# Spreading prefix matrices by halves of the chunks in an eight-core recurrence and mixture-of-experts kernel, with a new searched order

## The chip, the cores and the metric

The kernel runs on the 8 cores of one Trainium2 chip, with one launch. Each core computes a quarter of one of the two sequences, alone: no core talks to another. The time is the device time of the slowest core, in microseconds (us). Engines are called by their names or by the profile's letters: TensorE (PE), VectorE (DVE), ScalarE (ACT), GpSimd (POOL).

## The reference

The input x is (2, 1024, 128). Four residual steps follow each other: a linear recurrence ("attention a"), a dense mixture of 8 experts, a second recurrence ("attention b"), and the same mixture again.

```
x = x + attn_a(layernorm(x))
x = x + ffn(layernorm(x))          # silu(x@w_gate) * (x@w_up) @ w_down, all 8 experts, weighed
x = x + attn_b(layernorm(x))
x = x + ffn(layernorm(x))

# attn_b, per token t, for 16 heads of 8 channels; wkv is an 8x8 matrix per head:
tmp = einsum('bhj,bhjk->bhk', a * kn, wkv)
wkv = d[..., None] * wkv - kn[..., None] * tmp[:, :, None, :] + v[..., None] * rk[:, :, None, :]
out = einsum('bhij,bhj->bhi', wkv, r)
```

Everything is fp32. The recurrence of attention b runs over the tokens of a sequence, so the tokens before a core's own quarter matter for it, and each core computes the state that they leave.

## The kernel before, in words

**Passes.** The tokens of a core are handled in four passes of 256: three hold tokens before its quarter (the *prefix*, passes 0, 2 and 3) and pass 1 holds its *own*. Each pass goes through the first expert mixture on TensorE as 16 groups g of three matmul steps, `gate`, `up` and `down`; groups 0 to 63 are the first mixture, 64 to 79 the second, which only the own tokens need. ScalarE applies `silu`, VectorE multiplies (`hidden`) and adds. Fields for attention b come from the `front` of each pass: a norm, a transpose (`front_T`), products (`hid_low`, `hid_kv`, `tok_low`, `tok_kv`) and, on ScalarE, `squash`, `rates` and `decays`, until `relay` and `key_norms` lay keys out in lanes and `keys_copy` puts them where the steps read them.

**Chunks and steps.** The tokens before the quarter are cut in 32 chunks (`NC`), which lie in partitions, so all chunks advance at once: eight steps for each prefix pass, each five VectorE instructions (`carry_mul`, `carry`, `cut_mul`, `cut`, `value`) and three on GpSimd (`value_mul`, `deposit_mul`, `deposit`). They leave two things per chunk: a matrix (`onward`) and what was deposited (`gathered`). The own tokens have chunks too, and their matrices are chained on TensorE and ScalarE: the *hop train*, 32 times `hop` (TensorE), `unfold` (TensorE) and `hop_copy` (ScalarE), which begins near the end of pass 3. GpSimd's `expand` lays out the matrices for eight hops at a time.

**The chain over chunks.** When the last `cut` is done, `turned` 0 transposes `onward` and `gathered`. TensorE then spreads the turned matrices over partitions (`spread` 0 to 3, one PSUM bank each, by a product with a matrix of picks), ScalarE copies the four banks to SBUF (`chain_in` 0 to 3), and VectorE chains the chunks in two halves of 16, u = 0 and u = 1, with two small instructions for each chunk (`link_mul`, `link`). The ends of the two halves are put together (`blocks`, `late_blocks`, `blocks_T`, `stitch`, `onto_own`) and feed the own tokens' readout, the output layers of attention b and the second mixture.

**The order.** Each engine runs its own list in order. The lists come from a planner in the same file: it takes a duration for each operation from the table `TIMES`, goes through a plan of the program in time, and picks the ready operation with the highest rank. The rank is the longest path behind an operation plus a bonus from the table `LEAD`, whose numbers a search has found. `WARM` is a table of *fillers*: so many 128x128 products with the identity, of no use for the result, are put on TensorE ahead of a given step, behind what stands before it and ahead of what comes after.

Of the kernel before, what the change touches and what calls it, by code (L numbers as in the profile page):

```python
# [11 lines left out]
ACT = mybir.ActivationFunctionType  # L12
# [4 lines left out]
P = 128  # L17
# [19 lines left out]
NC = 32  # L37
# [39 lines left out]
class Op:  # L77
# [14 lines left out]
TIMES = {"expand": 2.3, "hop": 0.42, ("hop", NC - 1): 0.3, "unfold": 0.37 + FILL, "hop_copy": 0.28, ("hop_copy", NC - 1): 0.5, ("turned", 1): 0.73, ("turned", 2): 0.45, "late_blocks": 0.42, "stitch": 0.45, "stitch_copy": 0.28, ("link_mul", 1): 0.3, ("link", 1): 0.295, "keys_copy": 0.6, "hidden": 0.68, ("link_mul", 0): 0.235, ("link", 0): 0.23, "deposit": 0.72, "value_mul": 0.62,  # L92
         "carry_mul": 0.42, "deposit_mul": 0.62, "add": 0.605, "cut": 0.42, "cut_mul": 0.42, "add_pool": 0.72, "carry": 0.41, "value": 0.41,
         "decays": 1.7, "squash": 1.6, "chain_in": 1.09, "w_high": 1.05, "gelu_low": 0.98, "weigh": 0.62, ("change", 0): 0.42, "change": 0.86,
         "added": 0.72, "summed": 1.02, "removed": 0.685, "exp": 0.46, "relay": 1.54, "key_norms": 1.47, "readout": 0.72, "combine": 1.19,
# [10 lines left out]
         "hid_low": 1.03, "hid_kv": 1.03, "tok_low": 1.03, "tok_kv": 1.9, "hid_own": 1.03, "tok_own": 1.46, "bonus_sum": 0.7, "spread": 1.03,  # L106
         "blocks_T": 0.3, "onto_own": 0.7, "back_turn": 0.44, "back_T": 0.44, "o_hid": 1.03, "o_out": 2.0}
for KIND in ("in", "mid", "ffn", "front", "back"):
# [14 lines left out]
        ("mid_T", 0): (14, None), ("mid_T", 1): (25, None), ("gate", 0): (2, None), ("spread", 0): (5, None), ("blocks",): (59, None),  # L123
        ("back",): (57, None), ("back_T",): (10, None), ("o_hid",): (4, None), ("o_out",): (1, None), ("ffn", 4): (8, None),
# [24 lines left out]
LEAD = {"bonus_mul": -1229, "carry": -168, "cut_mul": -2295, "decays": -2752, "deposit": -2573, "down": -4425, "experts": -1241,  # L149
        "ffn_stats": 985, "front": -1054, "gate": -368, "hid_kv": 599, "hidden": 1222, "in_norm": -676, "in_stats": -304,  # L150
        "key_norms": -3323, "mid_add": 907, "own": -2745, "own_copy": 419, "prefix": 772, "read": -590, "scaled": 713, "silu": -75,
        "tok_low": 936, "up": 2439, "weigh": 41, "weights": -1841, ("experts", 1): 759, ("experts", 3): -4873, ("front", 0): 488,
        ("front", 1): 4545, ("front", 2): -1112, ("front", 3): 173, ("front_T", 3): 1059, ("front_stats", 0): -408, ("gate", 1): -318,
# [1934 lines left out]
```

## Time and profile before

| | us |
|---|---|
| median of 3 runs (lowest, highest) | 345.84 (344.93, 346.11) |
| the profiled execution | 346.05 |
| its span on the slowest core (core 3) | 344.0 |
| spans of the eight cores | 341.0 to 344.0 |
| PE busy | 326.5 (95%) |
| DVE busy | 244.7 (71%) |
| ACT busy | 153.0 (44%) |
| POOL busy | 139.4 (41%) |

Fillers count as busy time of PE. Rows of a timeline hold the start in us, the duration in us, the engine, the line, the operation, the tiles (out<-in) and shapes; "x2" means two instructions merged, and an fp32 matmul is two of them. A bracket at a row's end is the engine's idle time before the row and what released it. Rows of a table by stretches hold the stretch, its length, then for PE, PEld (weight loads), DVE, ACT and POOL the busy us and the number of instructions, the granted TensorE clock (1.00 is 2.4 GHz, 0.50 is 1.2 GHz), the DMA share and GB/s. The row PEclk of the page holds the granted clock of 40 equal slices, in tenths (9 is full).

### The profile page before, as it was taken

What the parts mean: (1) busy time and instruction counts of PE and PEld (TensorE: products, weight loads), DVE (VectorE), ACT (ScalarE), POOL (GpSimd) and SP (SyncE); (2) the same over time, 40 slices, a digit from 0 to 9 for tenths busy, and PEclk for the clock granted to TensorE, in tenths of its full rate; (3) what the DMA queues carried; (4) which work ended last, traced back from release to release, by engine and by line L of the source; (5) the groups of instructions that cost most, each with busy time, mean ns of one, the idle gap of its engine ahead of it and who ended that gap; (6) DMA issues with size and microseconds to landing.
All of it is one profiled execution on the core that took longest, in us unless ns stands there. A gap on an engine that the chain in (4) does not pass through costs nothing. (4 is left out here: it accounts for less than half of the span.)

```text
span 344.0 us, 6748 instructions; the slowest of 8 cores (341.0 to 344.0 us)
## 1 busy us (share of the span) xinstructions
PE 326.5 (95%) x2473; PEld 313.5 (91%) x2473; DVE 244.7 (71%) x630; ACT 153.0 (44%) x283; POOL 139.4 (41%) x199
## 2 busy tenths in 40 slices
PE   8898899999999999999999999979989999789996
PEld 8688799999999999999998999869989999589996
DVE  3688867444436999899999998968973978244433
ACT  0961326325579477953277534382114020352220
POOL 3296992000111376665343369976960000100000
PEclk9999899999999999999999999695558999999999
DMA  6995000000000000000000000000000000000000
GB/s 156 320 328 209 3 0 3 3 0 2 0 2 0 2 3 0 3 0 3 0 2 0 3 1 2 0 3 0 1 2 0 0 3 2 0 2 0 2 0 17
DMA packets 3776, 9.24 MB, mean 27 GB/s; under 512 B 672, under 2 KB 1312, under 8 KB 3616
## 3 DMA queue, kind: packets, MB, share of 16 engines
q1 hardware_dynamic: 3456, 8.54, 7.8%
q8 instruction: 20, 0.33, 0.4%
q10 hardware_dynamic: 288, 0.28, 0.3%
q14 instruction: 12, 0.10, 0.1%
HBM read 8.69 MB, written 0.13 MB: 26 GB/s over the span
## 5 line engine op out<-in xcount | busy, mean ns | idle before, releaser
L1258 PE MATMUL bank<-z_hi,w_lo 128*128 128x256 f32 x320 | 99.5, 311 | 0.7 <-DVE h_buf L1679 0.4
L1258 PE MATMUL bank<-z_lo,w_hi 128*128 128x256 f32 x320 | 90.5, 283 | 0.0
L1258 PE MATMUL bank<-z_hi,w_hi 128*128 128x256 f32 x320 | 90.3, 282 | 0.0
L1258 PE MATMUL bank<-w_down,h_buf 128*128 128x128 f32 x640 | 83.6, 275 | 0.0
L1110 ACT ACTIVATE s_buf<-bank 128x512 f32<-128x512 f32 x80 | 47.5, 598 | 81.0 <-PE bank L1258 80.3
L1679 DVE TENSOR_TENSOR h_buf<-s_buf,bank 128x512 f32<-128x512 f32 x80 | 54.6, 682 | 37.7 <-PE bank L1258 31.8
L1258 PEld LDWEIGHTS bank<-w_down,h_buf 128*128 128x128 f32 x640 | 77.7, 191 | 0.0
L1258 PEld LDWEIGHTS bank<-z_hi,w_lo 128*128 128x128 f32 x320 | 61.3, 192 | 1.7 <-issue 0.6
L1258 PEld LDWEIGHTS bank<-z_hi,w_hi 128*128 128x128 f32 x320 | 61.4, 192 | 0.3
L1258 PEld LDWEIGHTS bank<-z_lo,w_hi 128*128 128x128 f32 x320 | 60.8, 190 | 0.0
L1258 PE MATMUL bank<-ident 128*128 128x128 f32 x430 | 55.3, 290 | 1.6 <-POOL early L921 1.6
L1258 PEld LDWEIGHTS bank<-ident 128*128 128x128 f32 x430 | 53.6, 205 | 2.2 <-POOL early L921 1.6
L1687 DVE SCALAR_TENSOR_TENSOR x<-bank,cw,x 128x128 f32<-128x128 f32 x56 | 17.0, 345 | 11.4 <-PE bank L1258 11.1
L1258 PE MATMUL bank<-slides,early 128*128 128x136 f32 x62 | 20.1, 418 | 2.5 <-ACT slides L1210 1.9
L977 POOL TENSOR_TENSOR early_w<-onward,lanes 128x256 f32<-128x256 f32 x24 | 17.6, 735 | 5.9 <-DVE onward L1830 4.9
L1210 ACT ACTIVATE slides<-bank 128x136 f32<-128x136 f32 x31 | 8.7, 281 | 23.1 <-PE bank L1258 23.1
L986 POOL TENSOR_TENSOR normed_in<-early_w,lanes 128x256 f32<-128x256 f32 x23 | 15.0, 653 | 5.9 <-DVE early_w L1819 5.9
L966 POOL TENSOR_TENSOR x<-x,y_weighed 128x256 f32<-128x256 f32 x12 | 9.6, 799 | 18.8 <-ACT y_weighed L1120 18.8
L991 POOL TENSOR_TENSOR gathered<-gathered,normed_in 128x256 f32<-128x256 f32 x23 | 16.8, 729 | 0.5
L1258 PEld LDWEIGHTS bank<-slides,early 128*128 128x128 f32 x62 | 13.6, 267 | 3.6 <-ACT slides L1210 2.2
L947 POOL TENSOR_SCALAR var_eps_back<-moments_back 128x2 f32<-128x2 f32 x1 | 0.2, 217 | 36.5 <-DVE moments_back L1531 36.5
L1258 PEld LDWEIGHTS bank<-fold_rows,slides 128*128 128x128 f32 x64 | 14.6, 274 | 0.3 <-ACT slides L1210 0.2
(239 smaller groups left out, 520.9 us busy)
## 6 DMA issues: line engine op xcount, KB each, us to landing
ring<-in_gate_up SPq DMA_DIRECT2D x4, 512.0 KB, 8.6
w_down<-in_down SPq DMA_DIRECT2D x8, 256.0 KB, 10.9
pack<-in_pack SPq DMA_DIRECT2D x1, 1164.5 KB, 17.8
lanes<-in_gate_up SPq DMA_DIRECT2D x2, 512.0 KB, 11.8
x<-in_x SPq DMA_DIRECT2D x4, 128.0 KB, 4.8
fields<-in_gate_up SPq DMA_DIRECT2D x1, 512.0 KB, 14.0
work<-in_gate_up SPq DMA_DIRECT2D x1, 512.0 KB, 15.8
keep<-in_mask SPq DMA_DIRECT2D x1, 384.0 KB, 18.0
```

The lines of the kernel that those rows point to most:

```text
L947: step.inc(pool.tensor_scalar(var_eps[kind][:, b, :], moments[kind][:, b, :, 1], eps, None, ALU.add))
L966: pool.tensor_tensor(dst, dst, y_weighed[:, weighed(eg) % 2, :], ALU.add).then_inc(S["add_pool"], 1)
L977: pool.tensor_tensor(carried_prod[:, 1], by_row(onward[:]), over_rows(lane(PREFIX[k], VS + STEPS - 1 - n), N), ALU.mult).then_inc(S["value ...
L986: pool.tensor_tensor(by_row(to), over_columns(carried[:, n % 2, 1], N), over_rows(lane(PREFIX[k], RK + step_at), N), ALU.mult).then_inc(S[ ...
L991: pool.tensor_tensor(gathered[:], gathered[:], outer[:, n % 2], ALU.add).then_inc(S["deposit"], 1)
L1110: act.activation(s_buf[:, g % 2, :], bank("gate", g)[:], ACT.Silu).then_inc(S["silu"], 1)
L1210: act.activation(slide(c + 1), hop_bank(c), ACT.Copy).then_inc(S["hop_copy"], 1)
L1258: return pe.matmul(dst, lhs, rhs, start=start, stop=stop, **kw)
L1679: dve.tensor_tensor(h_buf[:, g % 4, :], s_buf[:, g % 2, :], bank("up", g)[:], ALU.mult).then_inc(S["hidden"], 1)
L1687: ins = dve.scalar_tensor_tensor(out=dst[:, i, :], in0=tile(bank("y", eg), i), scalar=cw[:, p % 2, i, e:e + 1], in1=dst[:, i, :], op0=ALU. ...
```

## The change

It has four parts.

- The four spreads are cut another way. Before, piece n held two of the eight columns for all 32 chunks, with two products of 256 columns. Now piece n holds four columns for half of the chunks (n // 2 is the half), with four products of 128 columns. Links of the first half need pieces 0 and 1, links of the second half pieces 2 and 3.
- Piece 1 is copied by VectorE (`piece_in`), the other three by ScalarE.
- `turned` 0 transposes `onward` alone and waits only for the last `cut`. `gathered` is turned by a new operation, `turned` 3, which waits for the last deposit; the links wait for it.
- Some durations in `TIMES`, the fillers in `WARM` and all of `LEAD` are new, so the order is new on every engine.

```diff
-TIMES = {"expand": 2.3, "hop": 0.42, ("hop", NC - 1): 0.3, "unfold": 0.37 + FILL, ...
+TIMES = {"piece_in": 0.95, ("turned", 0): 0.42, ("turned", 3): 0.68, "expand": 2.94, "hop": 0.46, ("hop", NC - 1): 0.3, "unfold": 0.42 + FILL, ...
...
-        ("mid_T", 0): (14, None), ("mid_T", 1): (25, None), ("gate", 0): (2, None), ("spread", 0): (5, None), ("blocks",): (59, None),
-        ("back",): (57, None), ("back_T",): (10, None), ("o_hid",): (4, None), ("o_out",): (1, None), ("ffn", 4): (8, None),
+        ("mid_T", 0): (11, None), ("mid_T", 1): (27, None), ("gate", 0): (2, None), ("spread", 0): (20, None), ("blocks",): (57, None),
+        ("back",): (57, None), ("back_T",): (6, None), ("o_hid",): (2, None), ("o_out",): (1, None), ("ffn", 4): (12, None),
...
-    op("dve", "turned", (2,), ("hop_copy", NC - 2), ("turned", 1))
+def piece_in(n):
+    return ("piece_in",) if n == 1 else ("chain_in", n)
...
-    op("dve", "turned", (0,), ("cut",) + END_OF_PREFIX, gathered_by(*END_OF_PREFIX))
+    op("dve", "turned", (0,), ("cut",) + END_OF_PREFIX, ("turned", 1))
+    op("dve", "turned", (3,), gathered_by(*END_OF_PREFIX))
+    op("dve", "turned", (2,), ("hop_copy", NC - 2))
     for n in range(4):
-        op("pe", "spread", (n,), ("turned", 0), ("picks",), takes=[(("spread", n), ("chain_in", n))])
-        op("act", "chain_in", (n,), ("spread", n))
+        op("pe", "spread", (n,), ("turned", 0), ("picks",), takes=[(("spread", n), piece_in(n))])
+        op("dve" if n == 1 else "act", piece_in(n)[0], piece_in(n)[1:], ("spread", n))
...
-                mm(dst[:, 0:TOK], pick[:, 2 * n, :], fin_T)
-                mm(dst[:, TOK:2 * TOK], pick[:, 2 * n + 1, :], fin_T).then_inc(S["spread"], 1)
+                for j in range(N // 2):
+                    ins = mm(dst[:, P * j:P * (j + 1)], pick[:, N // 2 * (n % 2) + j, :], fin_T.rearrange("p (i c) -> p i c", c=NC)[:, :, HALF * (n // 2):HALF * (n // 2 + 1)])
+                ins.then_inc(S["spread"], 1)
...
+            def piece_in_one():
+                dve.wait_ge(*done("spread", 1))
+                dve.tensor_copy(piece(1), bank("spread", 1)[:].rearrange("p (j i c) -> p j i c", j=N // 2, i=N)).then_inc(S["piece_in"], 1)
...
-                    dve.wait_ge(*done("chain_in", 3))
-                    dve.wait_ge(*done("turned", 0))
+                    dve.wait_ge(*done("chain_in", 2 * u))
+                    dve.wait_ge(*done(*piece_in(2 * u + 1)))
+                    dve.wait_ge(*done("turned", 3))
```

How the order moves is shown at three places. The first is TensorE from the last `down` of pass 3 (`w_down,h_buf`) on, and again from the last hops (`slides,early` is a hop, `fold_rows` and `work,ident` are its unfold) through the fillers (`ident`) to the spread (`early_w,pick`) and `blocks_T` (line 1464, then 1474). Before:

```order
L1258 MATMUL bank<-slides,early 128x136
L1258 MATMUL bank<-w_down,h_buf 128x128 x4
L1258 MATMUL bank<-fold_rows,slides 128x8
L1258 MATMUL bank<-work,ident 128x8
L1258 MATMUL bank<-slides,early 128x136
L1258 MATMUL bank<-fold_rows,slides 128x8 x2
L1258 MATMUL bank<-ident 128x128 x5
L1258 MATMUL bank<-early_w,pick 128x256 x8
L1258 MATMUL bank<-ident 128x128 x59
L1464 MATMUL bank<-ident,early_w 128x128
```

And now:

```order
L1267 MATMUL bank<-w_down,h_buf 128x128 x4
L1267 MATMUL bank<-slides,early 128x136
L1267 MATMUL bank<-fold_rows,slides 128x8
L1267 MATMUL bank<-work,ident 128x8
L1267 MATMUL bank<-slides,early 128x136
L1267 MATMUL bank<-fold_rows,slides 128x8 x2
L1267 MATMUL bank<-ident 128x128 x20
L1267 MATMUL bank<-early_w,pick 128x128 x16
L1267 MATMUL bank<-ident 128x128 x57
L1474 MATMUL bank<-ident,early_w 128x128
```

Hop 2 has moved from ahead of the last `down` to behind it; ahead of the spread stand 20 fillers in place of 5, and behind it 57 in place of 59.

The second place is ScalarE from the front of the last pass to the copies of the spread. `slides` is a hop copy, the three rows on `removal` and `sig` are `squash`, `rate` begins `rates`, `cum` begins `decays`, `keys_near` is the keys' copy and the four (three) copies to `early` are `chain_in`. Before:

```order
L1210 ACTIVATE slides<-bank 128x136
L1162 ACTIVATE removal<-bank,cols 128x256
L1164 ACTIVATE removal<-removal 128x256
L1166 ACTIVATE sig<-removal,one 128x8x32
L1170 ACTIVATE rate<-bank,halves 128x256
L1210 ACTIVATE slides<-bank 128x136 x6
L1205 ACTIVATE keys_near<-lanes 128x512
L1210 ACTIVATE slides<-bank 128x136 x12
L1213 ACTIVATE own_moves<-bank 128x16x8 x2
L1221 ACTIVATE early<-bank 128x2x8x32 x4
```

And now:

```order
L1172 ACTIVATE removal<-bank,cols 128x256
L1174 ACTIVATE removal<-removal 128x256
L1176 ACTIVATE sig<-removal,one 128x8x32
L1220 ACTIVATE slides<-bank 128x136
L1180 ACTIVATE rate<-bank,halves 128x256
L1220 ACTIVATE slides<-bank 128x136 x7
L1215 ACTIVATE keys_near<-lanes 128x512
L1220 ACTIVATE slides<-bank 128x136 x11
L1223 ACTIVATE own_moves<-bank 128x16x8 x2
L1231 ACTIVATE early<-bank 128x4x8x16 x3
```

Hop copy 11 has moved behind `squash`, and hop copy 19 ahead of the keys' copy.

The third place is VectorE at the end of the prefix steps. `onward` out of `cut_prod` is `cut`, the row on `cut_prod` is `cut_mul`, the transposes are `turned`, `state` and `late_state` are the links of the two halves. Before:

```order
L1819 TENSOR_REDUCE early_w<-early_w 128x32
L1892 STREAM_TRANSPOSE early<-slides 128x256
L1824 TENSOR_TENSOR cut_prod<-early_w,keys_near 128x256
L1830 TENSOR_TENSOR onward<-onward,cut_prod 128x4x8x8
L1896 STREAM_TRANSPOSE early_w<-onward 128x256
L1898 STREAM_TRANSPOSE early<-gathered 128x8x32
L1918 TENSOR_TENSOR early_w<-early,state 128x72
L1915 TENSOR_TENSOR early_w<-early,late_state 128x144
L1926 TENSOR_REDUCE state<-early_w 128x8
L1924 TENSOR_REDUCE late_state<-early_w 128x2x8
```

And now:

```order
L1834 TENSOR_TENSOR cut_prod<-early_w,keys_near 128x256
L1829 TENSOR_REDUCE early_w<-early_w 128x32
L1840 TENSOR_TENSOR onward<-onward,cut_prod 128x4x8x8
L1902 STREAM_TRANSPOSE early_w<-onward 128x256
L1908 STREAM_TRANSPOSE early<-gathered 128x8x32
L1905 STREAM_TRANSPOSE early<-slides 128x256
L1912 COPY early<-bank 128x4x8x16
L1933 TENSOR_TENSOR early_w<-early,state 128x72
L1941 TENSOR_REDUCE state<-early_w 128x8
L1930 TENSOR_TENSOR early_w<-early,late_state 128x144
L1933 TENSOR_TENSOR early_w<-early,state 128x72
L1939 TENSOR_REDUCE late_state<-early_w 128x2x8
```

`turned` 2 has moved behind the other two, the copy of piece 1 stands ahead of the links, and one pair of links of the first half ahead of the first of the second.

## Rows read from the trace of the kernel before

**Rows 1.** The page: granted clock by slice, one group (count | busy, mean ns).

```profile
PEclk9999899999999999999999999695558999999999
...
L1679 DVE TENSOR_TENSOR h_buf<-s_buf,bank 128x512 f32<-128x512 f32 x80 | 54.6, 682 | 37.7 <-PE bank L1258 31.8
```

**Rows 2.** Busy time by stretch: the expert passes, the last prefix steps.

```profile
39.10:212.30 173.20, 172.05 (x1415) 169.27 (x1415) 134.52 (x327) 99.72 (x175) 75.86 (x109) 0.99 0.01 1
...
237.40:256.30 18.90, 17.48 (x79) 16.99 (x78) 17.20 (x43) 4.37 (x15) 15.34 (x23) 0.50 0.00 0
```

**Rows 3.** Timeline of VectorE from the last steps to the blocks.

```profile
253.35 0.62 DVE L1892 STREAM_TRANSPOSE early<-slides 128x256 f32<-128x256 f32 x1
...
254.33 0.42 DVE L1830 TENSOR_TENSOR onward<-onward,cut_prod 128x256 f32<-128x256 f32 x1
255.16 0.45 DVE L1896 STREAM_TRANSPOSE early_w<-onward 128x256 f32<-128x256 f32 x1 [0.41 <-POOL gathered L991]
255.64 0.64 DVE L1898 STREAM_TRANSPOSE early<-gathered 128x256 f32<-128x256 f32 x1
263.26 0.23 DVE L1918 TENSOR_TENSOR early_w<-early,state 128x72 f32<-128x72 f32 x1 [6.99 <-ACT early L1221]
...
274.58 0.28 DVE L1939 TENSOR_TENSOR early_w<-head_ones,state 128x128 f32<-128x128 f32 x1
```

**Rows 4.** Timeline of TensorE: fillers, spread, fillers, `blocks_T`.

```profile
253.00 2.48 PE L1258 MATMUL bank<-ident 128*128 128x128 f32 x10
256.33 5.70 PE L1258 MATMUL bank<-early_w,pick 128*128 128x256 f32 x16 [0.85 <-DVE early L1898]
261.86 13.34 PE L1258 MATMUL bank<-ident 128*128 128x128 f32 x118
275.04 0.27 PE L1464 MATMUL bank<-ident,early_w 128*128 128x128 f32 x1
```

**Rows 5.** Timeline of ScalarE: hop copies, the keys' copy, the pieces.

```profile
214.76 0.28 ACT L1210 ACTIVATE slides<-bank 128x136 f32<-128x136 f32 x1 [0.59 <-PE bank L1258]
...
237.43 0.60 ACT L1205 ACTIVATE keys_near<-lanes 128x512 f32<-128x512 f32 x1 [1.24 <-DVE lanes L1754]
237.97 0.27 ACT L1210 ACTIVATE slides<-bank 128x136 f32<-128x136 f32 x1
...
252.21 0.28 ACT L1210 ACTIVATE slides<-bank 128x136 f32<-128x136 f32 x1 [1.02 <-PE bank L1258]
...
258.44 1.09 ACT L1221 ACTIVATE early<-bank 128x512 f32<-128x512 f32 x1 [4.81 <-PE bank L1258]
260.15 3.08 ACT L1221 ACTIVATE early<-bank 128x512 f32<-128x512 f32 x3 [0.62 <-PE bank L1258]
```

**Rows 6.** Busy time by stretch: around the spread, and near the first `gate`.

```profile
256.30:260.30 4.00, 3.97 (x9) 3.19 (x10) 0.00 (x0) 1.24 (x2) 0.00 (x0) 0.50 0.02 4
260.30:261.80 1.50, 1.50 (x8) 1.31 (x7) 0.00 (x0) 1.50 (x2) 0.00 (x0) 0.98 0.00 0
...
38.40:41.80 3.40, 3.32 (x16) 3.05 (x16) 3.10 (x18) 2.31 (x4) 3.26 (x15) 0.51 0.03 7
```

**Rows 7.** Timeline of TensorE: hops 0 and 2, `front_T` 3 and its products.

```profile
206.34 0.50 PE L1258 MATMUL bank<-slides,early 128*128 128x136 f32 x2 [0.44 <-POOL early L1018]
...
211.00 0.40 PE L1258 MATMUL bank<-slides,early 128*128 128x136 f32 x2
...
218.60 0.67 PE L1278 MATMUL bank<-ident,normed_front 128*128 128x128 f32 x2
...
220.23 3.25 PE L1258 MATMUL bank<-zb,pack 128*128 128x256 f32 x8
```

**Rows 8.** Timeline of ScalarE: `squash` of pass 3 begins.

```profile
226.25 0.47 ACT L1162 ACTIVATE removal<-bank,cols 128x256 f32<-128x256 f32 x1
```

**Rows 9.** Timeline of TensorE: `mid_T` 0, and `ffn_T` 0.

```profile
27.23 0.44 PE L1320 MATMUL bank<-ident,early 128*128 128x128 f32 x2 [1.51 <-DVE early L1627]
...
36.28 0.44 PE L1278 MATMUL bank<-ident,normed_ffn 128*128 128x128 f32 x2 [0.72 <-DVE normed_ffn L1559]
```

More of the change, by code:

```diff
@@ L147 @@
 LOAD = 1.38
[L149 to L153, printed above, removed]
-        ("gate", 4): 1845, ("hid_low", 0): 192, ("hidden", 2): 1604, ("hidden", 3): 4798, ("hops", 2): -1734, ("key_norms", 1): -1247,
[3 rows of a table removed]
-        ("op", "silu", 25): 1431, ("op", "tok_low", 0): -1031, ("op", "tok_low", 2): -1002, ("op", "wo_copy"): -3997, ("prefix", 1): -1184,
-        ("restart", 1): 1911, ("rk", 2): -1653, ("silu", 1): -435, ("silu", 3): 308, ("tok_low", 2): -93, ("tokens", 1): -2786,
-        ("up", 4): -868, ("value", 1): 699, ("weigh", 1): 893}
+LEAD = {"change": -2868, "decays": -8292, "deposit_mul": 290, "down": -4518, "experts": -3125, "ffn_rstd": -1244, "front": -350,
+        "gate": -2110, "hid_own": -872, "kh": -1055, "mid_out": -657, "own": -1547, "own_front": 428, "prefix": -5284, "tok_kv": 1779,
+        "tok_low": 765, "tokens": 418, "unmix": 2673, "up": -125, "weights": -3435, ("combine", 0): -1390, ("cut_mul", 0): 695,
+        ("deposit", 1): -3812, ("experts", 2): -3684, ("experts", 3): -2839, ("gate", 0): -1292, ("gate", 2): -1593, ("gate", 3): -573,
+        ("gate", 4): 707, ("hid_kv", 1): 490, ("hidden", 0): -461, ("hidden", 3): 1617, ("mid_add", 2): -4196, ("op", "add", 1): 284,
[4 rows of a table added]
+        ("op", "value", 1, 7): -1973, ("op", "weigh", 26): 548, ("op", "wo_copy"): -4544, ("prefix", 1): 2627, ("read", 3): -2929,
+        ("value", 1): 1047}
 GROUPS = {"front": ["front_stats", "front_rstd", "front_norm", "front_T", "front_z", "hid_low", "gelu_low", "hid_kv", "gelu_kv", "tok_low", "tok_kv", "squash",
@@ L1220, in chain_in @@
                 act.wait_ge(*done("spread", n))
-                act.activation(chain[:, :, :, 2 * n:2 * n + 2].rearrange("p c i j -> p j i c"),
-                               bank("spread", n)[:].rearrange("p (j i c) -> p j i c", j=2, i=N), ACT.Copy).then_inc(S["chain_in"], 1)
+                act.activation(piece(n), bank("spread", n)[:].rearrange("p (j i c) -> p j i c", j=N // 2, i=N), ACT.Copy).then_inc(S["chain_in"], 1)
             def blocks_copy():
@@ L1889, in turned @@
                     dve.transpose(own_T.rearrange("p w x -> p (w x)"), fin.rearrange("p w x -> p (w x)")).then_inc(S["turned"], 1)
+                elif u == 0:
+                    dve.wait_ge(*done("cut", *END_OF_PREFIX))
+                    dve.transpose(fin_T, onward[:]).then_inc(S["turned"], 1)
                 elif u == 2:
@@ L1893, in turned @@
                 else:
-                    dve.wait_ge(*done("cut", *END_OF_PREFIX))
                     dve.wait_ge(*done(*gathered_by(*END_OF_PREFIX)))
-                    step.inc(dve.transpose(fin_T, onward[:]))
-                    step.wait()
                     dve.transpose(chain[:, :, :, N].rearrange("p c i -> p i c"), gathered[:].rearrange("p (i k) -> p i k", i=N)).then_inc(S["turned"], 1)
+            def piece_in_one():
+                dve.wait_ge(*done("spread", 1))
+                dve.tensor_copy(piece(1), bank("spread", 1)[:].rearrange("p (j i c) -> p j i c", j=N // 2, i=N)).then_inc(S["piece_in"], 1)
             def chain_start():
```

13 lines of the change are left out of this document (8 added, 5 removed), and 7 rows, old and new, of the table LEAD.

## The prediction

> **What bounds the kernel now.** I looked first at the busy shares by stretch, then at the waits of the stretch where TensorE is not full, then at the rows around the changed lines. Between 39.1 and 212.3 us TensorE is busy for 172.05 of 173.2 us [rows 2]: there it is the bound, and no order of the work can give back more than the 1.15 us that is left. From 212.3 us to the last expert pass it is a chain of small steps that sets the time: the hop train and the front of the last pass, the last eight prefix steps on VectorE, the two transposes, the spread, the links. In this stretch the granted clock is half for long pieces: the slices show 5 where only hops run [rows 1], and 237.4 to 256.3 us has a mean of 0.50 [rows 2].
>
> The end of that chain reads so. The last `cut` is followed by an idle 0.41 us for GpSimd's last deposit, then the two transposes end at 256.28 [rows 3]. TensorE has done its five fillers from 253.00 on, idles 0.85 us, and spreads in 5.70 us [rows 4]. ScalarE takes the first piece at 258.44 and the other three in a row until 263.23 [rows 5]. VectorE, which waited 6.99 us for that, links from 263.26 to 274.58 [rows 3]. TensorE's 59 fillers end just when the blocks are ready, and `blocks_T` starts at 275.04 [rows 4].
>
> **What the change gives, part by part.** (1) `turned` of `onward` no longer waits for the last deposit and stands ahead of the other two transposes: the 0.41 us of waiting and the 0.64 us of the second transpose leave the path, 1.05 us. (2) `turned 2` took 0.62 us between the last `value` and `cut_mul` [rows 3], and now stands behind `cut`: some 0.55 us. If nothing else moved, the spread could start 1.6 us earlier. (3) The spread is 16 products of 128 columns in place of 8 of 256. A filler is the same instruction, 128 columns of fp32: 59 of them took 13.34 us [rows 4], 0.226 us each at full clock; so the spread costs 16 × 0.226 = 3.6 us at full clock, twice that at half. The columns are as many as before, so the split itself costs nothing that the rows show. (4) One piece goes to VectorE. Its copy is not in the trace; the nearest rows are the 0.68 us of the 128x512 product out of a bank [rows 1] and the 1.09 us of ScalarE's piece [rows 5]. It lies beside ScalarE's third piece, so I take nothing for it; without that cover it would cost the whole 0.68 to 1.09 us. (5) The links of the first half may begin two pieces earlier, but in VectorE's queue the first `link_mul` of the second half stands third. So only one pair, and at the end the last `link` of the late half, leave the path: 3 of 64 instructions, 3/64 × 11.32 = 0.5 us.
>
> **What it moves.** The new search changes the fillers ahead of the spread from 5 to 20, and here the gain is lost. They are behind the last hop in TensorE's queue, and the spread is behind them. How early is the last hop? Its copies are held in order on ScalarE around the keys' copy: `hop_copy` 19 now stands ahead of it. The keys' copy starts the last eight steps: from its end at 238.03 to that of the last `cut` at 254.75 are 16.7 us [rows 5, 3], without (2) 16.1. From the end of `hop_copy` 19, 238.24 [rows 5], to the first filler, 253.00, are 14.8 us, with 1.30 us a hop (0.28 and 1.02 of waiting) at half clock against 0.87 at full [rows 5]. From the end of `hop_copy` 19 the new order runs a copy of keys (0.60), the eight steps (16.1, and some 0.3 more in the first, below) and one transpose (0.45): 17.5 us. So between the last hop and the turned matrix lie 17.5 − 14.8 = some 2.7 us. Twenty fillers take 4.5 us at full clock and 9.0 at half. They can't fit.
>
> Where does the last hop lie? The last `down` of pass 3 now has one hop less ahead of it (some 0.3 of its 0.40 us) and the first hop, behind `gate` 63, no longer waits 0.44 us for GpSimd [rows 7]: −0.7 us. Hop 2 now comes behind that `down`; hop 8 is then reached about 0.5 us sooner than before, and `front_T` 3 goes ahead of `unfold` 8, about 1.0 us earlier than its 218.60 [rows 7]. Of that, an unfold between the two products of the front takes 0.7 us back (they took 3.25 us together [rows 7]), so `squash` begins about 0.2 us before its 226.25 [rows 8]. `hop_copy` 11 now stands behind `squash`, which puts some 0.27 us ahead of the rates, and `decays` stays about where it is. Hop 13 and the train follow: `hop_copy` 19 ends near 237.8, 0.4 us earlier than 238.24 [rows 5]. The keys' copy, behind it, comes 0.4 us later than now; GpSimd's `value_mul`, behind the last of the expansions, and one `value` more in the first step add about 0.3. So the gain of (2) is eaten here: the last `cut` ends near 254.85, the transpose near 255.35.
>
> Then the sum, on TensorE: fillers from 252.6 on. The granted clock rose 4.0 us after the spread had begun without a gap (0.50 until 260.3, then 0.98 [rows 6]). I take 4.0 us. The Trainium skill (TensorE: Matmul & The Clock Gate, "What's actually happening") calls half rate the default that sustained activity lifts; the trace agrees, and by it the fillers start at half rate too. In 4.0 us go 4.0/0.452 = 8.8 fillers, the other 11.2 take 2.5 us: end 259.1. Spread at full clock, 3.6 us: 262.7, where it ended at 261.86. Fifty-seven fillers at 0.226: 275.6, where `blocks_T` began at 275.04. The links: last spread at 262.9, the last piece 1.03 us behind it, links from 264.0 on, 10.8 us, blocks at 274.8 and done by 275.1: just hidden by the fillers. So **+0.6 us** at `blocks_T`. Behind it the 57 fillers of `back` are as before and the other counts (10 to 6, 4 to 2, 8 to 12) lie in waits. The last expert pass has the same products; its new order puts the first `down` one product earlier, which its hidden values allow. The profiled execution took 346.05 us, 0.21 over the median of the three runs; 346.05 + 0.6 = 346.65, and for the median 346.4. I write **346.5 us**, 0.2% over the median, which is within the 0.3% (1.0 us) that a measurement of this kernel can tell from no change.
>
> Bounds of this unknown: with nothing of the fillers at half clock they take 4.5 us, end at 257.1, and `blocks_T` comes at 273.6, −1.4 us. If it rises as late as 7.3 us after them (the fillers of before began at 253.0, and it rose at 260.3 [rows 4, 6]), they take 8.2 us and it is +2.3.
>
> **Rivals.** *A, the fillers fit.* If the hops of the last stretch ran at full clock, 0.43 us less each for 12 of them, the last would be done 5.2 us earlier, 7.9 us ahead of the transpose, and 20 fillers at full clock lie in the wait. Then the spread begins at 255.4 at full clock, ends at 259.0, the last piece at 260.2, the links at 271.0, and `blocks_T` is set by the fillers at 271.9: −3.1 us, 342.8 us. For it: fillers are there to lift the clock. Against it: the slices show half clock in the hop train wherever nothing denser runs [rows 1], and its instructions are the same. 0.17.
> *B, the clock rises late or not at all ahead of the spread.* Then 20 fillers take 9.0 us: 261.6, `blocks_T` at 278.1, +3.1 us: 349.0. It decides from a rise later than some 5 us after the last hop. 0.14.
> *C, a second cold stretch at the start.* Ahead of `mid_T` 0 stand 11 fillers in place of 14, so TensorE's gap of 1.51 us there [rows 9] grows to 2.2. The clock fell once near this place, 38.4 to 41.8 us at 0.51 [rows 6], after gaps of half as much. If it falls during the 27 fillers that follow, 3.4 us at half clock delay them by 1.5 us; 0.72 us of that lie in the wait for the normed tokens behind them [rows 9]: +0.8, 347.3 us. 0.12.
> *D, the new order gives more.* If the 1.15 us that TensorE idles in the expert passes goes [rows 2], and the train keeps the 1.0 us that `front_T` 3 gains, then −2.1 us: 344.4. VectorE is busy for 134.5 of the 173.2 us there [rows 2], so a worse fit is as well possible; that is in the forecast's own width. 0.12.
>
> **How the numbers follow.** Forecast 0.45, own range 345.4 to 347.4; A 0.17, B 0.14, C 0.12, D 0.12. Faster by over 0.3% (under 344.8): A and most of D: 0.26. Slower (over 346.9): B, most of C, a tenth of the forecast's width and a bit: 0.32. The rest, 0.42, within. The range leaves out most of A below and the outer half of B above: 344.0 to 348.8.
>
> **What would show it.** In the profile after: 20 fillers that begin at the end of the last hop and end three or more us after the first transpose; TensorE with no idle ahead of the spread, where it had 0.85; the spread at about 3.6 us, all at full clock; VectorE waiting 6 us or more ahead of its links still; `blocks_T` straight behind the fillers. If the spread begins less than 0.3 us after the transpose, the fillers fit and A is right. If the keys' copy comes more than 1 us away from 237.4, my reading of the front is wrong.

## The result and the profile after

The changed kernel takes **349.18 us** (4 executions, 348.66 to 349.44) against 345.79 of the kernel before on the same chip (344.93 to 346.11). The ratio is **1.010, interval 1.0079 to 1.0122**: slower by 3.4 us, 0.4 us above the range of the prediction. The profiled execution took 349.26 us, and its slowest core is core 5.

The cores of the changed kernel, with span and mean granted clock, come in two groups:

```profile
core 0: 344.6 us, clock 0.946
core 1: 346.7 us, clock 0.936
core 2: 346.3 us, clock 0.936
core 3: 346.0 us, clock 0.936
core 4: 344.3 us, clock 0.945
core 5: 347.1 us, clock 0.931
```

Cores 6 and 7 read like core 0. Four cores are some 2 us longer than the others, at a lower clock, and they decide the time. The page's slices of the granted clock (core 5), against the same row of [rows 1], show where:

```profile
PEclk9998999999999999999999998585569999699999
```

The low slices from the 25th to the 30th are the front and the hop train, as before. The 8 in the 4th is a half-clock stretch at 26.3 to 29.7 us, the one of rival C. The 6 in the 35th, 295 to 304 us, is new. By stretches on core 5 (columns as in [rows 2]):

```profile
39.10:210.40 171.30, 170.95 (x1409) 167.44 (x1409) 134.03 (x325) 96.05 (x170) 75.30 (x107) 1.00 0.01 1
231.10:258.40 27.30, 27.12 (x125) 26.97 (x125) 22.30 (x55) 5.52 (x20) 20.68 (x28) 0.50 0.00 1
258.40:296.00 37.60, 34.80 (x301) 33.75 (x300) 27.50 (x93) 5.74 (x8) 0.93 (x2) 1.00 0.00 1
296.00:302.80 6.80, 6.18 (x21) 4.42 (x22) 1.30 (x6) 2.42 (x4) 0.00 (x0) 0.50 0.00 0
```

The expert passes are as full as before. The clock is half from 231.1 to 258.4 us, and again for 6.8 us from 296.0 on; before, that slice of [rows 1] is at 9.

The same places as [rows 3 to 5], on core 5. TensorE:

```profile
252.43 7.56 PE L1267 MATMUL bank<-ident 128*128 128x128 f32 x40
259.83 3.74 PE L1267 MATMUL bank<-early_w,pick 128*128 128x128 f32 x32
263.40 12.89 PE L1267 MATMUL bank<-ident 128*128 128x128 f32 x114
276.13 0.27 PE L1474 MATMUL bank<-ident,early_w 128*128 128x128 f32 x1
```

VectorE:

```profile
254.32 0.45 DVE L1902 STREAM_TRANSPOSE early_w<-onward 128x256 f32<-128x256 f32 x1
255.50 0.64 DVE L1908 STREAM_TRANSPOSE early<-gathered 128x256 f32<-128x256 f32 x1 [0.73 <-POOL gathered L1001]
...
261.82 1.09 DVE L1912 COPY early<-bank 128x512 f32<-128x512 f32 x1 [5.27 <-PE bank L1267]
...
264.82 0.31 DVE L1930 TENSOR_TENSOR early_w<-early,late_state 128x144 f32<-128x144 f32 x1 [1.33 <-ACT early L1231]
...
275.65 0.28 DVE L1954 TENSOR_TENSOR early_w<-head_ones,state 128x128 f32<-128x128 f32 x1
```

ScalarE:

```profile
225.35 0.46 ACT L1172 ACTIVATE removal<-bank,cols 128x256 f32<-128x256 f32 x1
...
237.46 0.59 ACT L1215 ACTIVATE keys_near<-lanes 128x512 f32<-128x512 f32 x1
```

The fillers begin at the end of the last hop, and the spread behind them begins 5.06 us after the end of the transposition. It runs in 3.74 us at full clock. The piece on VectorE takes 1.09 us, and the links of the late half wait 1.33 us more for the others. From there to the blocks are 10.83 us, and the 57 fillers end as the blocks are ready.

Where the 3.2 us between the two slowest cores (343.95 us on core 3 before, 347.13 us on core 5) come from, each from the starts and ends of these instructions in the two traces:

| stretch | before | after | difference |
|---|---|---|---|
| start to first `gate` | 39.14 | 38.48 | −0.66 |
| to the end of the last `down` of pass 3 | 173.2 | 171.9 | −1.2 |
| to the start of the keys' copy | 25.13 | 27.04 | +1.9 |
| to the end of the first transposition (of before: its first half) | 18.17 | 17.31 | −0.86 |
| to the start of the spread | 0.73 | 5.06 | +4.33 |
| the spread | 5.70 | 3.74 | −1.96 |
| to `blocks_T` | 13.01 | 12.57 | −0.44 |
| to `onto_own` | 1.49 | 1.61 | +0.12 |
| to the first `gate` of the last pass | 27.29 | 29.17 | +1.88 |
| to the end | 40.1 | 40.2 | +0.1 |

The second row is [rows 6]: core 3 before ran at half clock from 38.4 to 41.8 us, and the other seven cores of that kernel did not (171.9 to 172.1 us there). The last big term, +1.88, is the stretch at 296 us. TensorE there, on core 5:

```profile
294.68 0.44 PE L1287 MATMUL bank<-ident,normed_front 128*128 128x128 f32 x2 [1.47 <-DVE normed_front L1569]
294.95 0.61 PE L1267 MATMUL bank<-ident 128*128 128x128 f32 x4
296.28 2.20 PE L1267 MATMUL bank<-early_w,pack 128*128 128x256 f32 x4 [0.72 <-DVE early_w L2010]
298.42 0.80 PE L1267 MATMUL bank<-ident 128*128 128x128 f32 x2
299.55 2.08 PE L1267 MATMUL bank<-pack,hid 128*128 128x128 f32 x8 [0.34 <-ACT hid L1250]
```

And on core 0, where the first two waits are the same and the clock stays up:

```profile
294.00 0.44 PE L1287 MATMUL bank<-ident,normed_front 128*128 128x128 f32 x2 [1.47 <-DVE normed_front L1569]
...
295.61 1.24 PE L1267 MATMUL bank<-early_w,pack 128*128 128x256 f32 x4 [0.72 <-DVE early_w L2010]
...
297.92 1.16 PE L1267 MATMUL bank<-pack,hid 128*128 128x128 f32 x8 [0.64 <-ACT hid L1250]
```

Before, with 10 and 4 fillers in these places, the first two waits were 0.57 and 0.28 us (core 3):

```profile
293.46 0.44 PE L1278 MATMUL bank<-ident,normed_front 128*128 128x128 f32 x2 [0.57 <-DVE normed_front L1559]
...
295.07 1.24 PE L1258 MATMUL bank<-early_w,pack 128*128 128x256 f32 x4 [0.28 <-DVE early_w L1995]
```

### The profile page after: what moved, and what is told of

Its sections match the earlier page's. It is cut to its first block and busy times, and to the rows that moved or that the text cites. A ratio compares the mean times of both kernels' runs of the same rounds, so it can differ in the third digit from the quotient of the medians.

```text
span 347.1 us, 6821 instructions; the slowest of 8 cores (344.3 to 347.1 us)
## 1 busy us (share of the span) xinstructions
PE 332.7 (96%) x2509; PEld 320.4 (92%) x2509; DVE 244.3 (70%) x631; ACT 149.3 (43%) x280; POOL 140.1 (40%) x199
## 5 line engine op out<-in xcount | busy, mean ns | idle before, releaser
L1267 PE MATMUL bank<-z_hi,w_lo 128*128 128x256 f32 x320 | 97.9, 306 | 0.4 <-issue 0.2
L1267 PE MATMUL bank<-ident 128*128 128x128 f32 x450 | 60.0, 297 | 1.6 <-POOL early L931 1.6
L1267 PEld LDWEIGHTS bank<-ident 128*128 128x128 f32 x450 | 58.6, 213 | 2.5 <-POOL early L931 1.6
L1267 PE MATMUL bank<-slides,early 128*128 128x136 f32 x62 | 21.1, 437 | 1.4 <-ACT slides L1220 1.2
L987 POOL TENSOR_TENSOR early_w<-onward,lanes 128x256 f32<-128x256 f32 x24 | 17.4, 726 | 11.2 <-DVE onward L1809 9.1
L1267 PEld LDWEIGHTS bank<-slides,early 128*128 128x128 f32 x62 | 14.3, 281 | 2.3 <-ACT slides L1220 1.4
L980 POOL TENSOR_TENSOR z_lo<-z_f,z_hi 128x256 fp32r<-128x256 f32 x5 | 3.6, 729 | 29.2 <-ACT z_f L1105 29.2
```

The costliest lines, as they stand in the source:

```text
L980: pool.tensor_tensor(z_lo[:, p % 2, :], z_f[:], z_hi[:, p % 2, :].bitcast(F32), ALU.subtract).then_inc(S["ffn_low"], 1)
L987: pool.tensor_tensor(carried_prod[:, 1], by_row(onward[:]), over_rows(lane(PREFIX[k], VS + STEPS - 1 - n), N), ALU.mult).then_inc(S["value ...
L1267: return pe.matmul(dst, lhs, rhs, start=start, stop=stop, **kw)
```

## The experiments

Ratios are to executions of the kernel before on the same chip. Filler counts were changed behind the planner, so that the order of all other instructions stands. "Restore products" in the expectations are `onto_own`, the "back transposes" are `back_T`, and the "hidden product of the output gate" is `o_hid`. The *tail* is what TensorE does from `onto_own` to the first products of the last expert pass. Its fillers are given as three counts, ahead of `back_T`, of `o_hid` and of the fourth FFN transposes: 10, 4 and 8 before, 6, 2 and 12 (the *thin tail*) in the changed kernel.

**The tail's fillers put back.**

```diff
-("back_T",): (6, None), ("o_hid",): (2, None)
+("back_T",): (10, None), ("o_hid",): (4, None)
```

> The changed kernel with the fillers of the tail alone put back: 10 ahead of the back transposes (6 in the change) and 4 ahead of the hidden product of the output gate (2 in the change); instruction order and all else as changed. Theory (the thinner fillers let the granted clock fall to half for some 7 us behind the links, which the trace of the changed kernel shows on cores 1, 2, 3 and 5, and not on the other four): the half-clock stretch at 295 to 303 us is gone on every core, the time from the first restore product to the first product of the last expert pass is 27.3 us on all cores instead of 29.2 on four of them, and the kernel takes 347.2 to 347.5 us, 1.8 us less than the changed one. Rival, as I had predicted (these fillers lie in waits and count for nothing): 349.2 us, the half-clock stretch stays or comes from something else, the order of the last stretch say.

Measured: 1.0046 (1.0029 to 1.0063), 348.06 us, so 0.55% or 1.9 us less than the changed kernel. TensorE of its slowest core, core 3:

```profile
294.90 0.44 PE L1288 MATMUL bank<-ident,normed_front 128*128 128x128 f32 x2 [0.57 <-DVE normed_front L1570]
...
296.51 1.24 PE L1268 MATMUL bank<-early_w,pack 128*128 128x256 f32 x4 [0.28 <-DVE early_w L2011]
```

The clock stays at 1.00 there on all eight cores, and `onto_own` to the last pass is 27.3 us on each. The theory holds; what I had costed at nothing costs 1.9 us on the cores that decide.

**Five fillers at the spread.**

```diff
-("spread", 0): (20, None)
+("spread", 0): (5, None)
```

> The changed kernel with 5 fillers ahead of the spread in place of 20, all else as changed. Theory (20 fillers do not fit between the last hop and the turned matrix and hold the spread 4.0 to 5.1 us behind it): the spread begins within 0.3 us of the first transpose. It then starts 4 us earlier but at half clock, so that it takes up to 7 us instead of 3.76, and the 57 fillers behind it, part of them at half clock too, set the start of the transposition of the blocks: 0.5 to 1.5 us sooner than in the changed kernel, 347.7 to 348.7 us. Rival (the fillers buy back in clock all that they cost): within 0.3 us of the changed kernel, 349.2 us, or slower, up to 350.5 us, if without them the clock rises later than 4 us after the spread has begun.

Measured: 0.998 (0.9959 to 1.0002), 345.72 us: 1.2%, some 4.1 us, less than the changed kernel, nearly three times the most that I expected. TensorE of core 2, and its clock at the spread:

```profile
252.65 2.48 PE L1268 MATMUL bank<-ident 128*128 128x128 f32 x10
255.05 4.68 PE L1268 MATMUL bank<-early_w,pick 128*128 128x128 f32 x32
259.57 12.89 PE L1268 MATMUL bank<-ident 128*128 128x128 f32 x114
```

```profile
252.70:256.80 4.10, 4.10 (x19) 3.88 (x19) 3.24 (x8) 0.45 (x2) 2.88 (x5) 0.50 0.02 4
256.80:259.80 3.00, 3.00 (x29) 3.00 (x29) 1.55 (x3) 2.03 (x3) 0.00 (x0) 0.99 0.00 0
```

The spread starts 0.05 us behind the transposition. The clock rises 3.5 to 5.9 us after the last hop, as with 20 fillers (3.8 to 6.1 us): in this order the 15 more do not raise it sooner. So the spread takes 4.4 to 5.5 us, not the 7 I had feared, and ends 3.3 to 3.4 us sooner on cores whose clock rises alike (transposition to the spread's end: 4.5 in place of 7.9 us, 5.5 in place of 8.8). The profiled execution has no half-clock stretch in the tail either, though the thin tail is in it. It is one of the fastest of twelve (344.15 us, of 343.94 to 347.75), so whether the others have none, and with it what makes up the rest of the 4.1 us, is not shown.

**All old counts in the new order, and the new code with the old tables.** The first sets the seven changed filler counts as before; the second has the new code, and `TIMES`, `WARM` and `LEAD` of the kernel before, with durations for the new operations added:

```diff
+("mid_T", 0): (14, None), ("mid_T", 1): (25, None), ("spread", 0): (5, None), ("blocks",): (59, None), ("back_T",): (10, None), ("o_hid",): (4, None), ("ffn", 4): (8, None)
...
-LEAD = {"change": -2868, "decays": -8292, "deposit_mul": 290, "down": -4518, ...
+LEAD = {"bonus_mul": -1229, "carry": -168, "cut_mul": -2295, "decays": -2752, ...
```

> The changed kernel, its code and its order of instructions, with every filler count as before (14 and 25 ahead of the middle transposes, 5 and 59 around the spread, 10 and 4 in the tail, 8 ahead of the fourth FFN transposes). Theory (the loss is in the counts: 1.9 us in the tail, some 0.5 to 1 at the spread, up to 0.8 at the start on some cores): 345.3 to 346.5 us, about the time of the kernel before. Rival (the new order of instructions around the hops and the front of the last pass costs by itself, the keys' copy coming 0.8 us later than I forecast): 347.0 us or more.

> The new code of the spread (transposition without the wait, halves of the chunks, one piece on VectorE, the new places of the three turns) planned with the old tables of durations, leads and filler counts: the change of the data flow alone. Theory (the code gains the 1.05 us of the unwaited transposition and some 0.5 of the moved second turn and the links, and costs nothing): 344.3 to 345.0 us, 0.8 to 1.5 us faster than the kernel before, with the spread started straight behind the first transpose and no half-clock stretch in the tail. Rival 1 (the 59 fillers behind the spread, not the links, set the transposition of the blocks, so that a spread of 5.7 us which starts 1.5 us earlier is all that comes through, or less if the clock rises later): 345.0 to 345.8 us, no measurable change. Rival 2 (the sixteen narrow products or the piece on VectorE cost more than the old form): over 346.5 us.

Measured: 0.9988 (0.9977 to 0.9999) and 0.9967 (0.9955 to 0.9979). The new code alone is a gain of 0.33%, 1.1 us; the new order then takes perhaps 0.2% of it (the two intervals touch, so this is not clear of noise), and the new counts cost 1.1%. In the run of the code alone the gain is as large as I expected, but by luck: counted from the keys' copy the spread ended some 2 us sooner, and 1.4 us of it were given back later, by a stretch that the theory had excluded. Its core 5:

```profile
256.70:301.40 44.70, 40.90 (x339) 38.47 (x338) 29.51 (x100) 8.91 (x14) 2.46 (x5) 1.00 0.00 1
301.40:304.80 3.40, 3.19 (x16) 3.22 (x16) 1.46 (x10) 2.66 (x6) 0.11 (x1) 0.51 0.00 0
```

All eight cores have such a stretch, which lengthens the last expert pass from some 40.2 us to between 41.4 and 41.7 us. Here 8 fillers stood ahead of the fourth FFN transposes, where the changed kernel has 12.

**Twenty fillers, and the thin tail, in the kernel before,** one in each run.

```diff
-("spread", 0): (5, None)
+("spread", 0): (20, None)
...
-("back_T",): (10, None), ("o_hid",): (4, None), ("ffn", 4): (8, None)
+("back_T",): (6, None), ("o_hid",): (2, None), ("ffn", 4): (12, None)
```

> The kernel before, with 20 fillers ahead of the spread in place of 5 and nothing else of the change. Theory (20 fillers do not fit behind the last hop, and the granted clock rises when it does, some 4 to 5 us after the last hop, whether fillers or the spread run then): TensorE goes from the fillers into the spread without idling, the spread begins 2.5 to 4 us later than in the kernel before but runs at full clock, 3.6 to 3.8 us in place of 5.6, and the blocks are transposed 1 to 2 us later: 347.3 to 348.3 us against 346.3 of the kernel before. Rival (in the old order, with its later transposed matrix, 20 fillers lift the clock for the spread and cost nothing): within 0.5 us of the kernel before.

> The kernel before, with the fillers of the tail of the change (6 in place of 10 ahead of the back transposes, 2 in place of 4 ahead of the hidden product of the output gate, 12 in place of 8 ahead of the fourth FFN transposes) and nothing else of it. Theory (the thinner first two let the clock fall on some of the cores, whatever stands ahead): a half-clock stretch between 293 and 303 us on some cores, on which the restore products to the first product of the last expert pass take 29.2 us in place of 27.3; the kernel takes 1 to 2 us more than before, 347.3 to 348.3 us. Rival (the fall needs the other order or the later links of the changed kernel): no such stretch on any core, the time as before within 0.5 us.

Measured: 1.0072 (1.0057 to 1.0087) for the 20 fillers. They do delay the spread, by 3.0 us, and shorten it to 3.62 us, so that `blocks_T` comes some 1 us later; the other 1.4 us are again a half-clock stretch in the last pass. In this order the 20 fillers do raise the clock sooner, 3.8 to 4.1 us behind the first filler where it took 7.2 to 8.7 us with five, so the part of my theory by which it rises when it does fell. With five, TensorE idled 0.85 us between the fillers and the spread [rows 4]. Core 1:

```profile
252.41 6.61 PE L1259 MATMUL bank<-ident 128*128 128x128 f32 x40
258.85 3.62 PE L1259 MATMUL bank<-early_w,pick 128*128 128x256 f32 x16
```

```profile
304.20:307.60 3.40, 3.26 (x15) 3.29 (x16) 1.45 (x10) 2.73 (x6) 0.04 (x1) 0.50 0.02 5
```

The thin tail alone: 1.0013 (1.0003 to 1.0023), and no half-clock stretch in the tail of any core. Here my theory fell: the same thin tail costs some 0.1% in the kernel before, and from `onto_own` to the last pass it is 27.3 us on every core, as without it. Core 6, its slowest:

```profile
285.00:303.00 18.00, 14.21 (x111) 12.35 (x110) 8.24 (x23) 3.76 (x7) 2.20 (x5) 1.00 0.00 1
```

**Which count, and under what condition.** Each tail count put back alone, and the kernel before with 20 fillers and the thin tail together:

```diff
+("back_T",): (10, None)
...
+("o_hid",): (4, None)
...
+("spread", 0): (20, None), ("back_T",): (6, None), ("o_hid",): (2, None), ("ffn", 4): (12, None)
```

> The changed kernel with 10 fillers ahead of the back transposes in place of 6, and the 2 ahead of the hidden product of the output gate left. Theory (what matters is TensorE's idle 1.47 us ahead of the back transposes, which 10 fillers shorten to 0.57 us): no half-clock stretch in the tail, 347.2 to 348.2 us as with both counts put back. Rival (the idle 0.72 us ahead of the hidden product counts as much, so that both counts are needed): the stretch at 295 to 303 us stays on some cores, 348.8 to 349.5 us.

> The changed kernel with 4 fillers ahead of the hidden product of the output gate in place of 2, and the 6 ahead of the back transposes left: the other half of the run that put both back. Theory (the idle 1.47 us ahead of the back transposes decides): the half-clock stretch stays on some cores, 348.8 to 349.5 us. Rival (the hidden product's gap decides): no such stretch, 347.2 to 348.2 us.

> The kernel before with 20 fillers ahead of the spread and the thin tail of the change (6, 2 and 12), in its old code and order. Theory (the thin tail lets the clock fall only where the earlier rise of the clock ahead of a fast spread has moved the core's clock against its work, as 20 fillers do): a half-clock stretch between 293 and 306 us on some cores, on which the restore products to the last pass take 29.2 us, and 348.3 to 349.5 us. Rival (the new order or the new code is needed for the fall): no such stretch; 12 fillers ahead of the fourth FFN transposes also take away the fall at 303 to 308 us that the old order showed with 20 fillers, and the kernel takes 346.8 to 347.4 us.

Measured: 1.0049 (1.0032 to 1.0066), 1.0039 (1.0025 to 1.0053) and 1.0047 (1.0029 to 1.0064). Either count alone takes the stretch away on every core; my theory that the longer wait decides fell. The third has no such stretch either, so 20 fillers are not the missing condition, and with 12 fillers ahead of the FFN transposes the one at 304 us is gone too. What separates the cores is where the work stands against the last rise of the clock. From the traces' records of the granted clock, the time from that rise to the start of `onto_own`:

| fillers ahead of `back_T`, `o_hid`, FFN | kernels | time since the rise, us | cores that fall in the tail |
|---|---|---|---|
| 6, 2, 12 | changed kernel; with 14 and 25 (below) | 19.3 to 19.4 | 7 of 7 |
| 6, 2, 12 | the same, and 5 fillers, and two runs on the kernel before | 16.1 to 17.4, or 19.5 to 20.8 | 0 of 33 |
| one or both put back | three runs above | 19.2 to 19.6 (five cores 19.3 to 19.4) | 0 of 9 |
| 10, 4, 8 | kernel before | 15.5 to 16.3 | 0 of 8 |
| 10, 4, 8 | code alone; old counts in the new order | 17.2 to 17.8 (two cores 16.5) | 12 of 14 (0 of 2) |
| 10, 4, 8 | before with 20 fillers | 20.6 to 20.7 | 8 of 8 |
| 10, 4, 12 | two fits, and the old front order (below) | 16.0 to 17.5 | 0 of 24 |

The falls with 10, 4 and 8 fillers lie behind the FFN transposes, at the first products of the last expert pass. So a thin place is harmless or costs 1.4 to 1.9 us, and which of the two goes with the time since the clock last rose; a few more fillers made it harmless at the same times. No run set that time by itself, so that it decides is read from these rows and not shown by an experiment.

**The start (rival C).**

```diff
-("mid_T", 0): (11, None), ("mid_T", 1): (27, None)
+("mid_T", 0): (14, None), ("mid_T", 1): (25, None)
```

> The changed kernel with 14 and 25 fillers at the two middle transposes in place of 11 and 27, all else as changed. Theory (11 let the clock fall at 26 to 31 us on five of the eight cores, my rival C, but the slowest cores of the changed kernel are set by the tail): no half-clock stretch at 26 to 31 us on any core, the first product of the expert passes some 0.5 us earlier on those cores; the kernel, whose slowest cores also fall in the tail, takes 348.2 to 349.0 us, at most 1 us less than the changed kernel. Rival (that stretch is a main part of the loss): 347.8 us or less.

Measured: 1.0089 (1.006 to 1.0119), 349.21 us: no gain. The changed kernel fell to half clock at 26 to 31 us on five cores, here on none of the eight, but cores that fell in the tail still decide. That stretch costs next to nothing: in the changed kernel `mid_T` 0 to the first `gate` takes 12.1 to 12.2 us on the five cores and 11.9 to 12.1 on the other three, so the 0.5 us that I expected to gain are not there. Core 3:

```profile
26.30:31.40 5.10, 5.10 (x48) 5.10 (x48) 3.63 (x14) 1.06 (x1) 3.95 (x5) 1.00 0.83 289
295.20:302.00 6.80, 6.09 (x21) 4.32 (x22) 1.30 (x5) 2.43 (x4) 0.00 (x0) 0.50 0.00 0
```

**The order of the front.** On the first fit of the next paragraph, the changed kernel with other filler counts: the keys' copy back ahead of `hop_copy` 19, and then the old order of hops 8 to 11, the hidden products and the `squash` as well.

```diff
-("hop_copy", 19), ("keys_copy", 3)
+("keys_copy", 3), ("hop_copy", 19)
...
-("exp_table",), ("squash", 3), ("hop_copy", 11)
+("exp_table",), ("hop_copy", 11), ("squash", 3)
```

> The best fit of the changed kernel's counts (5 fillers ahead of the spread, 10 and 4 in the tail, 14 and 25 at the start) with one copy more in its old place: the keys' copy of the last pass ahead of hop copy 19 on ScalarE, where the kernel before has it. Theory (behind that copy the keys wait for a train of hops at half clock, and the last eight steps with them): the first transpose ends 0.5 to 0.8 us earlier, counted from the end of the last down product of pass 3, and the kernel takes 343.2 to 343.5 us against 343.9 of that fit. Rival (the hop train is what is late at the end, and 0.6 us of keys' copy ahead of hop copy 19 delay it): the spread begins no earlier, 343.9 us or 0.3 more.

> As the run with the keys' copy in its old place, and in addition the front of the last pass in the old order: hop copy 11 ahead of the squash on ScalarE, and the hops, unfolds and hidden products 8 to 11 on TensorE as in the kernel before. Theory (an unfold between the two hidden products and the squash ahead of a hop copy make the squash some 0.7 us later, 8.8 us behind the transposition of the last normed tokens in place of 7.6 to 8.2): the squash comes 0.5 to 0.8 us earlier against the end of the last down product, and the kernel takes 342.7 to 343.2 us. Rival (what the squash gains the hop train loses, since hop 12 comes later): the time of the run with the keys' copy alone, within 0.3 us.

Measured: 0.994 (0.9916 to 0.9964) for the first, as the fit's 0.994. The gain that I expected, 0.4 to 0.7 us, is smaller than the 0.8 us to either side that this interval leaves, and there is no trace to read, so the first stays open. The second: 1.0025 (1.0003 to 1.0048), worse than the fit by 0.85%. Its theory and its rival both fell: the `squash` comes 14.2 to 14.5 us behind the last `down` on seven cores, where it came after 14.2 to 15.2 in the fit, and on six cores the keys' copy comes 13.7 us or more behind the `squash`, in place of 11.9 to 12.4. These pieces of the old order, put into the new one, do not carry the old time over.

**Two fits.** The changed kernel with counts that fit, and the new code with the old tables:

```diff
+("mid_T", 0): (14, None), ("mid_T", 1): (25, None), ("spread", 0): (5, None), ("back_T",): (10, None), ("o_hid",): (4, None)
...
+("spread", 0): (3, None), ("ffn", 4): (12, None)
```

> The changed kernel, its order of instructions kept, with the counts that the runs so far speak for: 5 fillers ahead of the spread, 10 and 4 in the tail, 12 kept ahead of the fourth FFN transposes, and 14 and 25 at the start as before. Theory (fillers that do not fit delay, fillers that are too few let the clock fall, and nothing else in the change costs much): the spread starts with the first transpose, no half-clock stretch behind 260 us and none at 26 to 31 us on any core, 343.5 to 344.7 us, faster than the kernel before by 0.5 to 0.8%. Rival (the stretches come anywhere, the counts only move them): another half-clock stretch on most cores, 345 us or more.

> The new code of the spread planned with the old tables, as in the run of the change of the data flow alone, with 3 fillers ahead of the spread in place of 5 and 12 ahead of the fourth FFN transposes in place of 8. Theory (in that run all eight cores had a half-clock stretch at 299 to 305 us, which made the last expert pass 41.5 us long in place of 40.1, and the last of the 5 fillers ended 0.5 us behind the transposed matrix): the spread starts within 0.1 us of the transpose, the stretch is gone, the last pass takes 40.1 us, and the kernel 343.2 to 344.0 us, faster than the kernel before by 0.7 to 0.9%. Rival (the half-clock stretch moves to another place in the tail, or 3 fillers let the clock rise later): 345 us, as that run.

Measured: **0.994** (0.9923 to 0.9956) and **0.9929** (0.9914 to 0.9944), 343.40 us. The second has the lowest time here, though the two intervals overlap. Both theories hold: the spread begins within 0.1 us of the transposition, and no core has a half-clock stretch behind the spread; in the second the last pass is back at 40.0 to 40.4 us. TensorE of its slowest core, core 3, and the place where the code alone fell to half clock:

```profile
252.66 1.63 PE L1269 MATMUL bank<-ident 128*128 128x128 f32 x6
254.46 4.96 PE L1269 MATMUL bank<-early_w,pick 128*128 128x128 f32 x32 [0.17 <-DVE early_w L1904]
259.26 13.34 PE L1269 MATMUL bank<-ident 128*128 128x128 f32 x118
```

```profile
299.00:305.00 6.00, 5.47 (x44) 5.25 (x45) 2.14 (x11) 3.82 (x9) 0.72 (x1) 1.00 0.01 3
```

## Why the prediction was wrong

**The step that failed** is the sentence that the other counts (10 to 6, 4 to 2, 8 to 12) lie in waits. They do lie in waits, and their columns cost nothing; but they kept the clock up. On the slowest cores the loss is 1.9 us, by the runs that put them back, one or both. With it the forecast of 346.5 would have been 348.4, inside my range. I had weighed the clock for 11 fillers at the start and for the 20 at the spread, and not for the 6 and 2.

**The 20 fillers.** That they don't fit is right: I wrote a spread from 259.1 to 262.7, measured were 258.6 to 259.8 and an end at 262.3 to 263.6. The rise of the clock, which I took at 4.0 us, came after 3.8 to 4.0 us on four cores and 5.8 to 6.1 us on the four that decide, which delays the spread by 1 us more. `blocks_T` came at 276.13, not 275.6. What I did not work out is the other side: that in this order the clock rises as early with five, so that the other 15 cost 3.3 us.

**The parts of the code.** Parts (1) and (2) together are right: the forecast was 1.6 us, and in the code with the old tables and 3 fillers the stretch from the keys' copy to the spread is 17.3 in place of 18.9 us. The split, which I took to cost nothing, costs 0.1 us: 3.74 us at full clock, where the old form took 3.62 at full clock in the kernel before with 20 fillers. The piece lies in a wait, at the upper bound of 1.09 us; VectorE's wait of 6 us or more came as 5.27 us ahead of the piece and 1.33 us behind it. The links take 10.83 us for 10.8.

**The front.** I had hop copy 19 earlier by 0.4 us and the keys' copy later by 0.4. The copy's start at 237.46, near 237.4, looks right, but only since core 5 had no half-clock stretch at 38 us: counted from the end of the last `down` it comes after 26.7 to 27.0 us on all cores, in place of 24.9 to 26.4, some 1.3 us later in the median. So that `blocks_T` came only 0.5 us later than forecast is luck too: on the slowest cores −1.9 us ahead of the front cancel +1.9 us in it. The cause of the longer front is open, since of the two runs on it one settles nothing and in the other theory and rival fell. The traces show two parts. One is the clock: before, four cores spent 10.8 to 11.4 us at half clock between that `down` and the keys' copy, and took 25.2 us or less; after, all eight spent more than 15 us. The other is not the time at half clock: at 16.7 us of half clock the copy came after 26.4 us before (core 7) and after 27.0 now (cores 2 and 3).

**The rivals.** A is excluded, since the spread waits for fillers on every core. B's time, 349.0, was met by luck: its condition, a rise later than 5 us after the last hop, held on the four cores that decide, but from the keys' copy to `blocks_T` that came to +1.1 us in place of B's +3.1, and the tail brought the 1.9. C happened, on five cores, and cost at most 0.2 us in place of 0.8. D did not show: the expert passes take 171.7 to 172.0 us, as on seven cores before.

The Trainium skill (TensorE: Matmul & The Clock Gate, "What's actually happening") says that the chip's watch on activity runs freely and isn't reset by a kernel. The table above agrees: the same instructions with the same waits fall on one core, 19.3 us after the last rise, and not on another of the same launch, 20.4 us after it.

## What to carry to other kernels

Fillers that lie wholly in a wait are free only while the clock stays up without them: before thinning them, look at TensorE's waits around the place on every core, and keep enough for the core that is worst placed. In these runs fillers ahead of the spread brought the clock up sooner only as far as they filled TensorE's idle time there: with three, five or 20 fillers and at most 0.2 us of idle time ahead of the spread, the clock rose 2.8 to 6.3 us behind the first filler, and only with 0.85 us or more of idle time did it take 7.2 to 8.7. Fillers beyond that only delayed the spread, so count them against the idle time. No run changed that idle time alone. When a new search comes with a change of code, time the code with the old tables too: here the code gained 0.33% and the tables turned it into a loss of 1.0%.

## What the runs showed of the hardware

- On core 5 of the changed kernel the clock fell at 296.0 us, and TensorE had no wait longer than 1.47 us since the rise at 258.4. With the code alone it fell on core 5 at 301.4 us, with no wait longer than 1.33 us since the rise at 257.1.
- It fell and rose at other times on each core of one launch; the cores of the changed kernel differ by 2.3 us in the time from the last hop to the rise (3.8 to 6.1 us).
- In some executions cores of a die ran at a granted clock of 0.81 for 5 to 15 us, beside the two levels. With the tail put back, core 1, like cores 0, 2 and 3, while cores 4 to 7 stay at 1.00:

```profile
315.40:320.20 4.80, 4.80 (x38) 4.80 (x38) 1.62 (x4) 1.19 (x2) 0.00 (x0) 0.81 0.01 3
```

It makes the last pass of these cores 40.9 to 41.0 us long, in place of 40.0 to 40.4.
